# Cross-attention: probabilities transposed by VectorE in 32x32 blocks, and the probability-times-keys product in native fp32 on sixteen 32x32 tiles of TensorE

### What is the reference?

```python
# x: (128, 64, 128), ctx_768: (128, 64, 96), 16 heads of 64, all fp32
h = layernorm(x) * gamma + beta
Q, K, V = h @ Wq, ctx @ Wk, ctx @ Wv          # split into 16 heads
attn = softmax(einsum('bihd,bjhd->bhij', Q, K), axis=-1) * HEAD_DIM ** -0.5
vals = einsum('bhij,bjhd->bihd', attn, V).reshape(B, 64, 1024)
return x + vals @ Wo + bo
```

### What does the change do?

VectorE's 32x32 block transpose writes the normalised probabilities to `p_t`, where partitions are 32 keys of one block for each 32 queries. The eight transposes on TensorE, their PSUM banks and both splits (`p_hi`, `p_lo`) are gone. U is computed in native fp32: a chunk `c` is 32 queries and has a row tile and a PSUM bank; the contraction over 64 keys is two matmuls of 32 rows (`b`); 96 columns are three column tiles of 32 (`j`). Twelve of the sixteen heads ("mains") take 384 columns a matmul; the fourth head of each quad ("rider") goes to the fourth column tile, 128 columns a matmul, so that its thirds land on partitions 96 to 127, where DMAs moved them before. The keys come in a second layout (`c_u`) by eight DMAs a group; the splits of the keys for U are gone. The first head of G moves ahead of U in TensorE's order.

```diff
-T_BANK, G_BANK, G_BANK_FIRST, U_BANK = (0, 3), (1, 2, 2, 4), (1, 2, 2, 3), (4, 0, 3, 1)
+G_BANK, G_BANK_FIRST, U_BANK = (1, 2, 2, 4), (1, 2, 2, 3), (4, 0, 3, 1)
 HSTEP = HEADS // GP
+MAINS = 12
+BLK = 32
 QUADS = HEADS // 4
 THIRD = DC // 3
+QUARTER = MAINS * BLK
...
-        u_sb = [sb(f"u_sb{i}", [P128, 2, HEADS, DTOK], F32R) for i in range(2)]
-        u_all = [sb(f"u_all{i}", [DC, BANK]) for i in range(2)]
+        u_sb = [sb(f"u_sb{i}", [P128, 2, MAINS, DTOK], F32R) for i in range(2)]
+        u_all = [sb(f"u_all{i}", [P128, QUARTER]) for i in range(2)]
...
-        c_in = sb("c_in", [P128, GSEQ, DC])
-        c_hh = [sb(f"c_hh{i}", [P128, GSEQ, DC], F32R) for i in range(2)]
-        c_ll = [sb(f"c_ll{i}", [P128, GSEQ, DC], F32R) for i in range(2)]
+        c_in = sb("c_in", [NK, GSEQ, DC])
+        c_u = [sb(f"c_u{i}", [P128, GP, 2, DC]) for i in range(2)]
...
-        p_hi = sb("p_hi", [P128, HP, P128], F32R)
-        p_lo = sb("p_lo", [P128, HP, P128], F32R)
+        p_t = sb("p_t", [P128, 2, HEADS, BLK])
...
         def u_chunk(u, p, c):
 
-            tok = p % 2 * P128 + c // 2 * 64
-            return u[(p - 2) // 2 % 2][0:DC, c % 2:HEADS:2, tok:tok + 64]
+            tok = p % 2 * P128 + c * BLK
+            return u[(p - 2) // 2 % 2][:, :, tok:tok + BLK]
 
         def u_bank(c):
-            return ps_r[0:DC, U_BANK[c], :].rearrange("p (h q) -> p h q", q=NQ)
+            return ps_r[:, U_BANK[c], 0:QUARTER].rearrange("p (h q) -> p h q", q=BLK)
+
+        def rider_third(c, j):
+
+            return ps_r[DC:P128, U_BANK[c], 0:QUARTER].rearrange("p (r j q) -> p r j q", j=3, q=BLK)[:, :, j, :]
+
+        def quads_of(rows, b):
+
+            return p_t[rows, b, :, :].rearrange("p (q four) x -> p q four x", four=4)
...
+            def load_u_keys(group, buf):
+                for c in range(CHUNKS):
+                    for b in range(2):
+                        sp.dma_start(c_u[buf][BLK * c:BLK * c + BLK, :, b, :], blk_dram[group, c // 2, b]
+                                     ).then_inc(c_u_in[buf], 16)
...
-            def move_thirds(p):
-
-                t = (p - 3) % 2
-                v = u_sb[(p - 3) // 2 % 2][:, :, :, t * P128:(t + 1) * P128].bitcast(F32)
-                v = v.rearrange("p a (q j) t -> p (a q) j t", j=4)
-                for j in range(3):
-                    sp.dma_start(v[DC:P128, :, j, :],
-                                 v[THIRD * j:THIRD * (j + 1), :, 3, :]).then_inc(u_moved[t], 16)
...
-            def softmax_high(it, p, half):
+            def u_from_bank(it, p, c):
...
                 g_from_bank(it, p, 0)
+                if has_last(like) and p % 2 == 0:
+
+                    wait(act, last_done, it, p, lambda P: (P - 6) // 2 + 1)
+                    nc.scalar.activation(o_t[:, :], ps_o[:, 0:DTOK], ACT.Identity, bias=bo_col[:, :]
+                                         ).then_inc(o_t_done, 1)
                 g_from_bank(it, p, 1)
...
-            def softmax_low(it, p, half):
+            def probs_blocks(it, p):
 
                 if has_u(step_like(it, p)):
-                    wait(dve, pt_hi_done, it, p, lambda P: u_count(P, 2) + half + 1)
-                    nc.vector.tensor_tensor(pt_half(p_lo, half), ps_r[:, T_BANK[half], :],
-                                            pt_half(p_hi, half).bitcast(F32), ALU.subtract).then_inc(pt_lo_done, 1)
+                    wait(dve, p_done, it, p, lambda P: P - 1)
+                    for c in range(CHUNKS):
+                        wait(dve, u_done[c], it, p, lambda P: 4 * u_count(P, 1))
+                    nc.vector.transpose(p_t[:, :, :, :].rearrange("p b h q -> p h b q"),
+                                        p_sb[p % 2][:, :, :].rearrange("p h (b k) -> p h b k", k=BLK)
+                                        ).then_inc(pt_done, 1)
...
-            def transpose_bank(it, p, half):
-
-                before = step_like(it, p) - 1
-                if half == 1 and before < 2:
-                    wait(pe, g_out, it, p, g_count)
-                elif half == 1:
-                    wait(pe, u_all_done, it, p, lambda P: u_count(P, CHUNKS - DVE_CHUNKS) - 1)
-                elif has_x(before):
+            def u_product(it, p):
+
+                like = step_like(it, p)
+                if not has_u(like):
+                    return
+                g, t, before = (p - 2) // GP % 2, (p - 2) % GP, like - 1
+                if p % GP == 2:
+                    wait(pe, c_u_in[g], it, p, lambda P: 128 * (P // (2 * GP) + 1))
+                wait(pe, pt_done, it, p, lambda P: u_count(P + 1, 1))
+
+                wait(pe, g_out, it, p, (lambda P: g_count(P) + 1) if has_g(like) else g_count)
+                wait(pe, u_lo_dve, it, p, lambda P: u_count(P, DVE_CHUNKS))
+                wait(pe, u_all_done, it, p, lambda P: u_count(P, CHUNKS - DVE_CHUNKS))
+                if has_x(before):
                     wait(pe, xt_out, it, p, x_count)
                 elif has_c(before):
                     wait(pe, ct_lo_done, it, p, c_count)
                 elif has_rows(before):
                     wait(pe, out_done, it, p, rows_count)
-                else:
-                    wait(pe, u_lo_dve, it, p, lambda P: u_count(P, DVE_CHUNKS))
-
-            def softmax_half(it, p, half):
-
-                if not has_u(step_like(it, p)):
-                    return
-                if half == 0:
-                    wait(pe, p_done, it, p, lambda P: P - 1)
-                transpose_bank(it, p, half)
-                for j in range(4):
-                    heads = slice(8 * half + 2 * j, 8 * half + 2 * j + 2)
-                    last = nc.tensor.transpose(ps_r[:, T_BANK[half], j * P128:(j + 1) * P128],
-                                               p_sb[p % 2][:, heads, :].rearrange("p h k -> p (h k)"), ident[:, :])
-                last.then_inc(pt_done, 1)
-
-            def u_pair(it, p, s):
-
-                if not has_u(step_like(it, p)):
-                    return
-                g, seq = (p - 2) // GP % 2, 2 * ((p - 2) % GP) + s
-                if s == 0:
-                    if p % GP == 2:
-                        wait(pe, c_ll_done, it, p, lambda P: P // GP + 1)
-                    wait(pe, pt_lo_done, it, p, lambda P: u_count(P + 1, 2))
-
-                    wait(pe, u_lo_dve, it, p, lambda P: u_count(P, DVE_CHUNKS))
-                    wait(pe, g_out, it, p, g_count)
-                elif has_g(step_like(it, p)):
-                    wait(pe, g_out, it, p, lambda P: g_count(P) + 1)
-                else:
-                    wait(pe, u_all_done, it, p, lambda P: u_count(P, CHUNKS - DVE_CHUNKS))
-                for keys_part, probs, first, final in ((c_hh, p_hi, True, False), (c_hh, p_lo, False, False),
-                                                       (c_ll, p_hi, False, True)):
-                    for par in range(2):
-                        rows = slice(64 * par, 64 * par + 64)
-                        last = nc.tensor.matmul(ps_r[0:DC, U_BANK[2 * s + par], :], keys_part[g][rows, seq, :],
-                                                probs[rows, :, 64 * s:64 * s + 64], start=first, stop=final)
-                        if final:
-                            last.then_inc(u_done, 1)
+
+                pe.sem_inc(u_begun, 1)
+
+                def main(c, b):
+                    rows = slice(BLK * c, BLK * c + BLK)
+                    for j in range(3):
+                        third = slice(THIRD * j, THIRD * j + THIRD)
+                        last = nc.tensor.matmul(ps_r[third, U_BANK[c], 0:QUARTER], c_u[g][rows, t, b, third],
+                                                quads_of(rows, b)[:, :, 0:3, :], start=(b == 0), stop=(b == 1))
+                        if b == 1:
+                            last.then_inc(u_done[c], 1)
+
+                def rider(c, j, b):
+                    rows = slice(BLK * c, BLK * c + BLK)
+                    last = nc.tensor.matmul(rider_third(c, j), c_u[g][rows, t, b, THIRD * j:THIRD * j + THIRD],
+                                            quads_of(rows, b)[:, :, 3, :], start=(b == 0), stop=(b == 1))
+                    if (j, b) == (2, 1):
+                        last.then_inc(u_done[c], 1)
+
+                for b in range(2):
+                    for c in range(CHUNKS):
+                        main(c, b)
+                    for n in range(3 * b, 3 * b + 3):
+                        for c in range(CHUNKS):
+                            rider(c, n // 2, n % 2)
...
-                    for t in range(2):
-                        wait(pe, u_moved[t], it, p, lambda P: 16 * 3 * ((P - 5) // 2 + 1))
+                    wait(pe, u_lo_dve, it, p, lambda P: u_count(2 * ((P - 5) // 2) + 4, DVE_CHUNKS))
+                    wait(pe, u_lo_pool, it, p, lambda P: u_count(2 * ((P - 5) // 2) + 4, CHUNKS - DVE_CHUNKS))
...
-                softmax_half(it, p, 0)
-                softmax_half(it, p, 1)
+                if like >= B_STEPS:
```

(89 more changed lines are left out.)

### What did one profiled run look like?

How to read it: one execution, slowest core, us unless ns; L and a number is a source line. 1 busy time by engine, 2 the same in 40 slices (tenths; PEclk the granted TensorE clock), 3 DMA queues, 4 the chain that set the end, 5 groups by cost and what they waited for, 6 DMA issues and landing times.

```text
span 689.1 us, 12791 instructions
## 1 busy us (share of the span) xinstructions
PE 663.5 (96%) x4156; PEld 467.7 (68%) x4156; DVE 463.6 (67%) x720; ACT 520.8 (76%) x926; POOL 375.5 (54%) x291
## 2 busy tenths in 40 slices
PE   7998999999999999999999999999999999999887
PEld 7865667667766766776676677667667666766666
DVE  2538777676766767676676767767676776767860
ACT  3578887887778788777878877887887788777660
POOL 0416656555664665566466556646655664665551
PEclk9999999999999999999999999999999999999997
DMA  5103231322313132231313323231332323122331
GB/s 145 54 1 85 53 85 45 79 70 69 89 50 84 42 78 70 69 87 50 84 40 75 75 69 84 53 84 38 75 77 69 83 54 84 36 57 62 73 81 47
DMA packets 97702, 46.59 MB, mean 68 GB/s; under 512 B 21840, under 2 KB 97360, under 8 KB 97680
## 3 DMA queue, kind: packets, MB, share of 16 engines
q1 hardware_dynamic: 97104, 45.76, 27.2%
q10 hardware_dynamic: 576, 0.53, 0.3%
HBM read 16.52 MB, written 4.19 MB: 30 GB/s over the span
## 4 chain that ended last, share of the span: by engine, by line
PE 86%; ACT 5%; DVE 4%; issue 2%; DMA 2%; SPq 0%; POOLq 0%; POOL 0%; ACTq 0%; DVEq 0%
PE ps_s L799 17%; PE ps_r L875 14%; PE ps_r L693 10%; PE ps_r L851 8%; PE ps_r L694 8%; PE ps_r L695 8%; PE ps_o L693 5%; PE ps_o L695 5%; PE ps_o L694 5%; ACT h_t L452 2%; DVE ct_lo L587 2%; DVE p_lo L636 1%; DMA c_in<-in_ctx 1%; ACT ct_hi L443 1%; PE ps_r L700 1%
## 5 line engine op out<-in xcount | busy, mean ns | idle before, releaser
L413 POOL TENSOR_TENSOR p_sb<-p_sb,rowinv 128x1024 f32<-128x1024 f32 x64 | 121.7, 1902 | 230.0 <-DVE rowinv L658 230.0
L426 POOL TENSOR_TENSOR u_sb<-u_all,u_sb 96x512 fp32r<-96x512 f32 x128 | 162.0, 1286 | 25.9 <-ACT u_all L482 25.7
L459 ACT ACTIVATE g_sb<-ps_r 128x512 f32<-128x512 f32 x240 | 142.7, 600 | 40.0 <-PE ps_r L695 33.7
L474 ACT ACTIVATE u_sb<-ps_r 96x512 fp32r<-96x512 f32 x256 | 132.7, 593 | 20.4 <-PE ps_r L875 20.3
L799 PE MATMUL ps_s<-g_sb,h_t 128*64 128x512 f32 x512 | 124.0, 605 | 0.4 <-ACT h_t L452 0.4
L467 ACT ACTIVATE p_hi<-ps_r 128x512 fp32r<-128x512 f32 x128 | 69.6, 595 | 72.5 <-PE ps_r L851 72.5
L693 PE MATMUL ps_o<-u_sb,b_hi 128*128 128x256 f32 (+1 forms) x396 | 122.1, 308 | 0.8 <-DMA u_sb<-u_sb 0.8
L636 DVE TENSOR_TENSOR p_lo<-ps_r,p_hi 128x512 fp32r<-128x512 f32 x128 | 82.2, 685 | 58.5 <-ACT p_hi L467 58.5
L695 PE MATMUL ps_o<-u_sb,b_lo 128*128 128x256 f32 (+1 forms) x396 | 112.8, 285 | 0.0
L694 PE MATMUL ps_o<-u_sb,b_hi 128*128 128x256 f32 (+1 forms) x396 | 112.6, 284 | 0.0
L643 DVE TENSOR_TENSOR u_sb<-ps_r,u_sb 96x512 fp32r<-96x512 f32 x128 | 82.0, 680 | 42.6 <-ACT u_sb L474 42.4
(11 more groups left out here) (84 smaller groups left out, 912.3 us busy)
## 6 DMA issues: line engine op xcount, KB each, us to landing
u_sb<-u_sb SPq DMA_DIRECT2D x192, 128.0 KB, 2.4
c_in<-in_ctx SPq DMA_DIRECT2D x32, 192.0 KB, 3.4
x_in<-in_x SPq DMA_DIRECT2D x16, 256.0 KB, 3.0
x_res<-in_x SPq DMA_DIRECT2D x32, 128.0 KB, 2.5
out_x<-x_res SPq DMA_DIRECT2D x32, 128.0 KB, 2.4
g_sb<-in_L_xattn_Wq ACTq DMA_DIRECT2D x1, 512.0 KB, 5.5
g_sb<-in_L_xattn_Wo SPq DMA_DIRECT2D x1, 512.0 KB, 10.1
g_sb<-in_L_xattn_Wk SPq DMA_DIRECT2D x1, 384.0 KB, 5.0
```

The costliest lines, as they stand in the source:

```text
L413: nc.gpsimd.tensor_tensor(probs[:, :, :], probs[:, :, :], rowinv[:, :].unsqueeze(2).to_broadcast([P128, HEADS, NK]), ALU.mult).then_inc(p_ ...
L426: nc.gpsimd.tensor_tensor(u_chunk(u_lo, p, c), u_all[n][:, :].rearrange("p (h q) -> p h q", q=NQ), u_chunk(u_hi, p, c).bitcast(F32), ALU.s ...
L459: nc.scalar.activation(g_sb[(p // GP + 1) % 2][:, HSTEP * (p % GP) + i, :], g_bank(i, step_like(it, p)), ACT.Copy).then_inc(g_out, 1)
L474: nc.scalar.activation(u_chunk(u_hi, p, c), u_bank(c), ACT.Copy).then_inc(u_hi_done, 1)
```

### What were the times without the change?

| what | value |
|---|---|
| time before, median of 3 runs | 685.62 us (685.58 to 689.63) |
| the profiled execution | 691.06 us, span 689.1 us |
| TensorE matmul busy | 663.5 us, 96% |
| VectorE busy | 463.6 us, 67% |
| ScalarE busy | 520.8 us, 76% |
| GpSimd busy | 375.5 us, 54% |
| chain that ended last | TensorE 86%, ScalarE 5%, VectorE 4% |
| one `p_lo` subtraction of VectorE (128x512), two in a step | 685 ns |
| one pass of VectorE over 128x1024 (`rowsum`) | 1220 ns |
| one `u_sb` eviction of ScalarE (96x512), four in a step | 593 ns |
| granted TensorE clock, mean | 0.993 |

### Did it help?

The kernel now needs 0.66% more time.

The changed kernel takes 691.24 us (median of 11 runs, 690.44 to 697.64); the kernel before took 689.92 us in runs beside it (median of 11, 685.58 to 692.7). The ratio of the time after to the time before is 1.0066, with a 95% interval of 1.0036 to 1.0097: slower by two thirds of a per cent, where 655 us were forecast. The eleven runs of the kernel before fall into two groups, three of 685.58 to 686.19 us and eight of 689.44 to 692.7 us; the forecast counts from 685.62 us, the median of the first three runs, and the traced execution (691.06 us) belongs to the upper group. The two profiled executions happen to have the same span, 689.1 us.

What follows compares the result with a forecast made beforehand. TensorE was taken to bound the kernel; per step, transposes 0.85, idle time 0.17 and old U 1.56 us go, new U adds 2.1 us. The 0.48 us saved, times 64, is 31 us, giving 655 us, range 616 to 692 us.

Steps and rivals of the forecast that it cites:

- the price of the new U: TensorE, each step: 48 native fp32 matmuls, 96 records, estimated at 20 to 23 ns a pair, 2.1 us for U.
- full parallelism: New U on TensorE: sixteen tiles streaming together need 1.28 us, one pair in 13 ns; would give about 613 us.
- TensorE bounds the kernel, and a step is worth what leaves its list: TensorE, 64 steps: busy 96% of the span, 86% of the chain; the change is worth the matmul work removed.
- VectorE's transpose: VectorE, each step: one transpose of about 1.2 us replaces two `p_lo` passes of 0.69 us; VectorE stays behind TensorE.
- 0.17 us a step of idle time: TensorE, ahead of the eight old transposes: idle time of 10.9 us over 64 steps, counted as removed.
- the sum: TensorE, each step: 0.85 + 0.17 + 1.56 - 2.1 = 0.48 us saved.
- the whole forecast saving of 31 us: Whole kernel: 0.48 us saved a step, times 64 steps, giving 655 us.
- The strongest rival named: New U: pairs every 35 ns, U 3.4 us, 0.8 us a step lost, about 737 us; slower by over 1%: 0.17.

### Why was the prediction wrong?

**The main cause: the sixteen tiles are not kept busy together.** The step that failed is the price of the new U. The prediction took it for 2.1 us a step, at 20 to 23 ns for a pair of weight load and matmul; no row of the kernel before showed such a pair, and the value was chosen between the 13 ns of full parallelism (1.28 us of streaming) and the 73 ns between the old kernel's narrowest pairs. U takes 2.50 us, which is more than the old U and the eight transposes that it replaces (1.56 + 0.85 = 2.41 us), so the saving was spent before it was made. With the riders (24 matmuls of 128 columns) left out, U took 1.72 us and the kernel 636.17 us; with the mains (24 of 384 columns) left out, U took 1.44 us and the kernel 619.93 us. They use different tiles, and if they had overlapped in full, the whole would take 1.72 us; it takes 2.50. The riders thus add 0.78 us a step, 50 us over 64 steps. Against the forecast, 2.50 - 2.1 = 0.40 us a step are missing, 25.6 us.

**Why they do not overlap.** It is no fixed price per matmul. The same 48 matmuls took 2.50 us in the changed kernel's order, 2.75 us with one rider per row tile between the halves of the mains (709.47 us), and 2.82 us with all mains first (717.67 us). Nor do the tiles slow each other down once they work: the second records of the mains start 0.35 us into U with and without riders beside them, and with all mains first the last main record starts 1.31 us into U, exactly as with the riders left out. What the order changes is when a matmul gets its turn: with all mains first, 39 of the 48 rider records start only from 1.52 us on. The delay depends in part on the length of the mains: with the mains cut from 384 to 128 columns and every instruction kept, U fell to 1.87 us, although the riders' own tiles had the same 1.28 us to do. And it depends in part on the number of matmuls: 0.43 us above the riders alone stayed in that run, and 24 mains of 32 columns took 0.25 us more than the same work as 8 mains of 96 columns (1.72 against 1.47 us). The signals are not the cause: the changed kernel has 16 matmuls of U that raise a semaphore and the run of riders alone has 4, and in both the first score starts 0.20 us after the last record of U.

In the timeline the first 16 matmuls, 64 records of weight loads and matmuls, come in a burst: 32 weight loads start within 0.13 us, the next one only at 0.22 us; all second records of the 16 have begun 0.42 us into U, and the next main starts only 0.98 us after U began. The Trainium skill, "TensorE: Matmul & The Clock Gate", gives TensorE's queue a depth of 64 with a partial reorder window (the table at its head); the burst of 64 records agrees with that. The Trainium skill, "TensorEngine Tiling (Array Packing)", Key Properties, says that tiles operate independently and can load and multiply in parallel; within the burst the trace agrees (twelve mains start 0.007 us apart), over the whole of U it does not (2.50 us against 1.72). So that matmuls come in late is shown; by what rule one behind the burst is let in was not settled. If each waited only for those ahead of it to start and for its own tile, U in the changed kernel's order would take about 1.5 us (an estimate from 1.28 us of streaming and about 0.2 us to change the tiling). If each sixteen waited for the sixteen before, the riders alone would show holes, and they show none: their records start at most 0.09 us apart.

**TensorE bounds the kernel, and a step is worth what leaves its list: right.** Leaving out the riders shortened U by 0.78 us and, with the pauses at the branch that went with it, the kernel by 55 us. VectorE's transpose took 1.24 us as priced, and the work taken from ScalarE and GpSimd brought nothing.

**Missed: 0.17 us a step of idle time, 10.9 us in all, was to go.** The waits ahead of the transposes are gone, but TensorE now waits 10.1 us for the blocks that VectorE transposes, 12.6 us in all ahead of U. The transposes and the old U had 14.9 us of idle time ahead of them, so 2.3 us were won and not 10.9. Of the 10.1 us, 4.7 are four waits at the end of the kernel, where there is no G to fill the time. Most of the rest is a third of a microsecond in one step of four, the one where VectorE has norm statistics to do ahead of the transpose; in the steps with a residual ahead of it U does not wait.

**Missed: the longer program.** TensorE stood still at five branches of the loop, 7.7 us; the branch instructions took 3.5 to 3.9 us each, where they took 0.22 to 0.24 us in the kernel before. In the runs with half of U's matmuls left out the pauses were gone, the branches took 0.22 to 0.25 us and the instruction queue fetched 19 packets instead of 83. With the short mains, where U took only 1.87 us but the program was as long as before, there were 6.8 us of pauses and 83 packets. So the length of the loop body brings them, not U's duration: all four kernels with 2299 instructions of TensorE in one turn of the loop have them, and the four with 1531 or fewer have not. That the engine waits there for its instructions is the reading that fits; no row names what it waited for.

**Not counted in the sum: the start.** The first scores start at 18.3 us in the changed kernel and at 25.8 us in the traced execution of the kernel before:

```profile
18.28 1.94 PE L773 MATMUL ps_s<-g_sb,h_t 128*64 128x512 f32 x8 [0.36 <-ACT h_t L439]
```

```profile
25.80 1.94 PE L799 MATMUL ps_s<-g_sb,h_t 128*64 128x512 f32 x8 [0.36 <-ACT h_t L452]
```

In the one before, the load of the keys that TensorE waited for took 8.66 us instead of 6.34 us and was the second of two, where the changed kernel has one. And its 96x256 matmuls came every 0.21 us until 20.8 us, those of the changed kernel every 0.12 us from 11.0 us on. The trace's first entry of a full granted clock stands at 20.8 us in the kernel before and at 5.9 us in the changed one; before them the trace records no granted clock. The wider spacing up to there fits the lower of the two clock levels (1.2 instead of 2.4 GHz), which is argued and not shown. How much of it the change causes can't be told from one trace of before, and that this trace came from the slower of its two groups of runs may be chance.

**How the parts add up.** The two traced executions took 691.06 and 690.95 us, so between them the whole forecast saving of 31 us is missing. U's 25.6 us, the 8.6 us of idle time not won and the 7.7 us at the branches make 42; less the 7.5 us of the start it is 34, 3 us more than there are to explain. One thing that was not counted goes the right way: the old transposes also spread the last product's matmuls on either side of them, 0.21 in place of 0.12 us from one of them to the next behind the transposes, 0.09 us in both steps read. Against 655 us the kernel is 36 us late; 4.3 of these come from the base, as the forecast counted from 685.62 us and the median of eleven runs of the kernel before is 689.92 us.

The strongest rival named, pairs of weight load and matmul at no less than 35 ns and 737 us, did not come true either: 2.50 us over 96 pairs are 26 ns, and that average is no price.

### What carries over to other kernels?

Price a tiled product by a run of each kind of its matmuls alone and then together: what sixteen tiles could stream in parallel (1.28 us here) was only half of what they took (2.50 us), as the later matmuls of the one instruction stream got their turn late, the more so the longer and the more numerous those ahead of them were. Count instructions as well as columns: doubling TensorE's records cost time in U, and 7.7 us more where the loop branches. And before crediting a removed wait, look at who makes the data that the same engine will wait for next.

### What did the runs show that was not expected?

- Leaving out the 24 long matmuls is worth 1.06 us a step, and leaving out the 24 short ones, with a third of the columns, is still worth 0.78 us.
- Three 32-column matmuls on three column tiles are slower than one of 96 columns with the same stream, 1.72 against 1.47 us in all.
- A branch of the loop on TensorE takes 3.3 to 3.9 us where one turn has 2299 instructions of TensorE, and 0.22 to 0.25 us where it has 1531 or fewer.
